# Four PSUM banks for the up products of the 32-expert layers, and the state-space phase's first norm moved into the layer ahead

## The diff under test

It has three parts. First, the up products of ffn0 turn through banks 2 to 5 in place of 2 and 3, and the wait before an up product becomes one for `h` of four slots before (five in the first four slots of a group, since the shared slot uses none). Second, the first norm of the state-space phase (statistics, powers, normalized rows, transposes, evacuation into `xT`) is issued by the engines in given slots of the last two groups of the ffn0 phase ahead, through the bank MISC and the buffer `xn`. Third, the first half's chain behind it is ordered otherwise: silu of the convolution comes before the gate's evacuation, the exponential of `A_log` sits behind the silus, and the low parts of B and C, the sum, `delta` and `du` are made on VectorE in place of GpSimd and ScalarE. Buffers move so that `xT` lies outside the ffn0 weights.

```diff
-            ("ms", [P, SUP], FP32), ("ms2", [P, SUP], FP32), ("xT", [P, SSM_K - 1 + NT], FP32),
+            ("ms", [P, SUP], FP32), ("ms2", [P, SUP], FP32), ("xn2", [P, 2, SUP, C], FP32),
...
+            def up_bank(self, par, q):
+                return banks[2 + (q % 4 if self.kind == 0 else (par * self.slots + q) % 3)]
+            def ups(self, q):
+                return 3 if self.kind == 1 else 4 if q >= 4 else 5
...
+        SSM_AHEAD = {"vector": {12: "stats0", 16: "stats1"}, "gpsimd": {13: "pow0", 17: "pow1"},
+                     "scalar": {15: "xn0", 21: "norm0", 22: "xn1", 25: "norm1"}, "tensor": {20: "norm0", 24: "norm1"}}
...
+                    if last and m.ahead and q in SSM_AHEAD[lane]:
+                        m.ahead(m, SSM_AHEAD[lane][q])
...
-                e.wait_ge(m_h, mm + (CREDIT - 1))
-                three(UB[b][:, :], 1, q, D["xh"][par][:, :], D["xl"][par][:, :], True, True).then_inc(m_up, 1)
+                if not isinstance(mm, int) or mm + CREDIT + 1 > m.ups(q):
+                    e.wait_ge(m_h, mm + (CREDIT + 1 - m.ups(q)))
+                three(m.up_bank(par, q)[:, :], 1, q, D["xh"][par][:, :], D["xl"][par][:, :], True, True).then_inc(m_up, 1)
...
+                    if m.ahead and isinstance(j, int) and j == NSUP - 1:
+                        e.wait_ge(s_evac, 2)
...
         SSM_FIRST = {
-            "tensor": ("norm", "c0", "c1", "g", "ts", "bc", "dt"),
-            "scalar": ("xn0", "xn1", "norm", "c0", "c1", "g", "silu", "ts", "bc", "dt", "exp", "ln", "mid"),
-            "vector": ("stats0", "stats1", "w"),
-            "gpsimd": ("pow0", "pow1", "rest", "low", "sum", "delta", "du")}
+            "tensor": ("c0", "c1", "g", "ts", "bc", "dt"),
+            "scalar": ("c0", "c1", "silu0", "g", "silu1", "neg", "ts", "bc", "dt", "exp", "ln"),
+            "vector": ("low", "w", "du"),
+            "gpsimd": ()}
...
+                elif what == "low":
+                    e.wait_ge(s_evac, product(0, "bc") + 1)
+                    V.tensor_tensor(D["r"][:, :], D["v0"][:, :], D["bc"][0:96, 0, :], ALU.subtract).then_inc(s_rest, 1)
+                    e.wait_ge(s_rest, 1)
+                    for j in (1, 2):
+                        last = V.tensor_copy(D["bc"][32 * j:32 * (j + 1), 0, :], D["r"][32 * j:32 * (j + 1), :])
+                    last.then_inc(s_mid, 1)
+                    e.wait_ge(s_mid, 1)
+                    V.tensor_tensor(D["bc"][64:96, 0, :], D["r"][64:96, :], D["bc"][64:96, 0, :], ALU.subtract).then_inc(s_low, 1)
+                elif what == "du":
+                    e.wait_ge(s_ln, 1)
+                    for blk in range(2):
+                        V.tensor_tensor(D["lz"][:, blk, :], D["zr"][:, blk, :], D["lz"][:, blk, :], ALU.add).then_inc(s_sum, 1)
+                    e.wait_ge(s_w, 1)
+                    for blk in range(2):
+                        e.wait_ge(s_sum, blk + 1)
+                        V.tensor_tensor(D["delta"][:, 0, blk, :], D["lz"][:, blk, :], D["ez"][:, blk, :],
+                                        ALU.subtract).then_inc(s_delta, 1)
+                    for blk in range(2):
+                        e.wait_ge(s_delta, blk + 1)
+                        V.tensor_tensor(D["du"][:, 0, blk, :], D["delta"][:, 0, blk, :], D["cv"][:, 0, blk, :],
+                                        ALU.mult).then_inc(s_du, 1)
...
+                elif what == "silu0":
+                    e.wait_ge(s_evac, product(0, "c1") + 1)
+                    S.activation(D["cv"][:, 0, :, :], D["cv"][:, 0, :, :], ACT.Silu).then_inc(s_silu, 1)
+                elif what == "silu1":
+                    e.wait_ge(s_evac, product(0, "g1") + 1)
+                    S.activation(D["gs"][:, 0, :, :], D["gs"][:, 0, :, :], ACT.Silu).then_inc(s_silu, 1)
+                elif what == "neg":
+                    S.preload_act_table(ACT.Exp)
+                    S.activation(D["negA"][:, :, :], ssm_A_log[:, :, :], ACT.Exp).then_inc(s_neg, 1)
...
-                    for u in range(2):
+                    for u in range(2) if c else (int(what[4]),):
                         e.wait_ge(xn_ready, c * 2 + u + ln0 + 1)
                         for k in range(SUP):
-                            last = T.transpose(PROD[u][:, k * P:(k + 1) * P], D["xn2"][:, u, k, :], ident[:, :])
+                            last = T.transpose((PROD[u] if c else MISC)[:, k * P:(k + 1) * P], D["xn2"][:, u, k, :] if c else xn[:, k, :],
+                                               ident[:, :])
```

More of the change, by code:

```diff
@@ L174, in build @@
             ("negA", [P, 2, SSM_N], FP32), ("last", [P, 2 * SSM_N], FP32))}
-        used = 4 * (2 * SUP + SSM_K - 1 + NT + 8 * W + 10 * W + W + 4 * SSM_N)
+        used = 4 * (2 * SUP + 2 * SUP * C + 8 * W + 10 * W + W + 4 * SSM_N)
         sb("ssm_pad", [P, (F0_BYTES - used) // 4], where=region)
@@ L179, in build @@
         ssm.update({n: sb("ssm_" + n, shape, dt, region) for n, shape, dt in (
-            ("ts", [SSM_R, W], FP32), ("r", [96, W], FP32), ("bc", [96, 2, W], BF16), ("xn2", [P, 2, SUP, C], FP32),
+            ("ts", [SSM_R, W], FP32), ("r", [96, W], FP32), ("bc", [96, 2, W], BF16),
             ("delta", [P, 2, 2, W], FP32), ("du", [P, 2, 2, W], FP32), ("bs", [P, 2, 2, W], FP32), ("dbu", [P, 6, W], FP32),
-            ("st", [P, 4, W], FP32), ("sc", [P, 4, W], FP32), ("yb", [P, 2, NT], FP32))})
+            ("st", [P, 4, W], FP32), ("sc", [P, 4, W], FP32), ("yb", [P, 2, NT], FP32), ("xT", [P, SSM_K - 1 + NT], FP32))})
         region.close()
@@ L511, in build @@
         m_zeros = sem("m_zeros")
-        GB, UB, YB, MISC = banks[0:2], banks[2:5], banks[6], banks[7]
+        GB, YB, MISC = banks[0:2], banks[6], banks[7]
         CREDIT = 2
@@ L521, in build, with __init__ @@
         class Mlp:
-            def __init__(self, kind, calls):
+            def __init__(self, kind, calls, ahead=None):
                 self.kind = kind
+                self.ahead = ahead
                 self.slots = SLOTS0 if kind == 0 else SLOTS1
@@ L527, in __init__ @@
                 self.steps = 5 if kind == 0 else 10
-                self.ups = 2 if kind == 0 else 3
                 self.per_row = 32 if kind == 0 else 16
@@ L736, in gated @@
                 slot, routed = par * m.slots + q, q < m.routed
-                bank = UB[slot % m.ups]
+                bank = m.up_bank(par, q)
                 e.wait_ge(m_silu, mm + (CREDIT + 1))
@@ L758, in weighted @@
                     e.wait_ge(m_hl, mm + (CREDIT + 1 - m.ring))
-                    nc.vector.tensor_tensor(D["h"][:, slot % m.ring, :], UB[slot % m.ups][:, :], D["wb"][:, q % WB_RING, :],
+                    nc.vector.tensor_tensor(D["h"][:, slot % m.ring, :], m.up_bank(par, q)[:, :], D["wb"][:, q % WB_RING, :],
                                             ALU.mult).then_inc(m_h, 1)
@@ L956, in up @@
             def up(par, j, q, mm, rr):
-                b = (par * m.slots + q) % m.ups
-                e.wait_ge(m_h, mm + (CREDIT + 1 - m.ups))
-                three(UB[b][:, :], 1, q, D["xh"][par][:, :], D["xl"][par][:, :], True, True).then_inc(m_up, 1)
+                e.wait_ge(m_h, mm + (CREDIT + 1 - m.ups(q)))
+                three(m.up_bank(par, q)[:, :], 1, q, D["xh"][par][:, :], D["xl"][par][:, :], True, True).then_inc(m_up, 1)
             def back(par, j, q, mm):
@@ L1587, in ssm_sync, with ssm_vector @@
                                 ).then_inc(s_bs[G % 2], 16)
-        def ssm_vector(e, ln0, opening):
+        def ssm_vector(e, ln0, opening, ahead=None):
             D = ssm
@@ L1595, in prep @@
                     i = c * 2 + int(what[-1])
+                    if ahead:
+                        e.wait_ge(m_nb, ahead[0].sup0 + NSUP)
                     e.wait_ge(s_nb, i)
                     ln_vector_stats(e, i + ln0, i, negate=True)
+                elif what == "low":
[20 more added lines that the diff above has]
+                                        ALU.mult).then_inc(s_du, 1)
                 elif what == "w":
@@ L1638, in back @@
                     V.tensor_tensor(D["sc"][:, u % RING, :], D["st"][:, u % RING, :], CBANK[:, :], ALU.mult).then_inc(s_mult, 1)
+            if ahead:
+                prep(ahead[1], 0)
+                return
             V.memset(D["xT"][:, 0:SSM_K - 1], 0.0).then_inc(s_const, 1)
@@ L1648, in ssm_vector, with ssm_pool @@
             prep("result", NB - 1)
-        def ssm_pool(e, ln0, opening):
+        def ssm_pool(e, ln0, opening, ahead=None):
             D = ssm
@@ L1656, in prep @@
                     i = c * 2 + int(what[-1])
-                    if i:
-                        e.wait_ge(xn_ready, i + ln0)
+                    e.wait_ge(xn_ready, i + ln0)
                     ln_pool(e, i + ln0)
@@ L1688, in prep @@
                     e.wait_ge(s_mid, c + 1)
[L1689 to L1692, removed]
+                    e.wait_ge(s_dbu, (c - 1) * UNITS + 2 * (12 + 2))
```

(43 more changed lines are left out.)

## The computation

```python
x = x + linear_attention(_layernorm(x))      # lin
x = x + L0_ffn(_layernorm(x))                # ffn0: 32 experts, hidden 64, top 8, and a shared one
x = x + rnn(_layernorm(x))                   # rnn
x = x + L0_ffn(_layernorm(x))                # ffn0 again
x = x + L1_attn_a(_layernorm(x))             # ssm: the state-space phase
x = x + L1_ffn(_layernorm(x))                # ffn1: 8 experts, hidden 128, top 2
x = x + mlstm(_layernorm(x))
x = x + L1_ffn(_layernorm(x))

# L0_ffn, for every expert e and token t
gate = silu(x @ Wg[e] + bg[e]);  up = x @ Wu[e] + bu[e]
out += w[t, e] * ((gate * up) @ Wd[e] + bd[e])

# L1_attn_a, on the layer norm's result
xn = x * rsqrt(mean(x * x) + 1e-6) * norm_scale
hidden, gate = split(xn @ in_w + in_b)
conv = silu(causal_conv4(hidden));  gate = silu(gate)
ts, B, C = split(conv @ xproj_w)
delta = softplus(ts @ dt_w + dt_b);  A = -exp(A_log)
state_t = exp(A * delta_t) * state + delta_t * B_t * conv_t     # a scan over the tokens
y_t = (state_t . C_t + D * conv_t) * gate_t;  result = y @ out_w + out_b
```

## The kernel as it stood

| | |
|---|---|
| time, median of 3 | 2238.34 us (2229.47 to 2243.45) |
| the profiled execution's own time | 2228.72 us |
| its span in the profile | 2227.0 us |
| mean granted TensorE clock | 0.921 |
| busy: TensorE, VectorE, ScalarE, GpSimd | 83%, 72%, 57%, 54% |
| first ffn0 phase, stretch 115 to 458 us | TensorE busy 317.51, VectorE 229.06 |
| second ffn0 phase, stretch 566 to 884 us | TensorE busy 297.53, VectorE 217.15 |
| border, stretch 884 to 950 us | TensorE busy 31.84, VectorE 10.01, clock 0.73 |
| rest of the state-space phase, 950 to 1490 us | TensorE busy 416.78, VectorE 496.80 |

### One profiled run, no edit

The page is one execution under the profiler, slowest core; times in us unless marked ns, Lnnn a source line. Parts: engine busy times, 40 slices in busy tenths (PEclk is TensorE's granted clock), DMA queues, the critical chain, the costliest instruction groups (busy, mean ns, idle before and its releaser), DMA issues. The chain is left out here.

```text
span 2227.0 us, 29218 instructions
## 1 busy us (share of the span) xinstructions
PE 1856.0 (83%) x8076; PEld 1235.6 (55%) x8076; DVE 1610.3 (72%) x3588; ACT 1260.9 (57%) x2285; POOL 1202.3 (54%) x1048
## 2 busy tenths in 40 slices
PE   7789999978899999477777887768888699978888
PEld 5667767745676777123333332336665265656666
DVE  6666676662666666179989999987888555656887
ACT  5356666632666666556566656536665433325665
POOL 1345555540455556278887878754555033433555
PEclk9789999967999999789999999899998799977999
DMA  6023333300333333012111212102221000002223
GB/s 160 1 92 106 101 98 107 112 10 0 102 108 99 101 105 101 20 50 74 57 67 58 67 57 75 59 28 85 88 84 49 1 1 1 1 1 67 82 82 114
DMA packets 82950, 148.82 MB, mean 67 GB/s; under 512 B 14983, under 2 KB 22404, under 8 KB 82820
## 3 DMA queue, kind: packets, MB, share of 16 engines
q1 hardware_dynamic: 82820, 147.32, 20.8%
HBM read 143.60 MB, written 3.67 MB: 66 GB/s over the span
## 5 line engine op out<-in xcount | busy, mean ns | idle before, releaser
L879 POOL TENSOR_TENSOR mlp_hl<-mlp_h,mlp_hh 128x512 fp32r<-128x512 f32 x416 | 536.4, 1291 | 444.7 <-ACT mlp_hh L825 436.2
L825 ACT ACTIVATE mlp_hh<-mlp_h 128x512 fp32r<-128x512 f32 x416 | 262.2, 630 | 242.7 <-PE bank L897 132.4
L895 PE MATMUL bank<-mlp_xh,f_hi 128*128 128x512 f32 x800 | 339.6, 424 | 61.4 <-DVE mlp_h L759 52.6
L1723 POOL TENSOR_TENSOR ssm_dbu<-ssm_du,ssm_bs 128x512 f32<-128x512 f32 x256 | 318.0, 1274 | 31.5 <-DVE ssm_st L1626 31.5
L747 DVE SCALAR_TENSOR_TENSOR bank<-bank,bu_sb,mlp_sil 128x512 f32<-128x512 f32 x256 | 193.8, 757 | 181.5 <-ACT mlp_sil L837 178.2
L897 PE MATMUL bank<-mlp_xh,f_lo 128*128 128x512 f32 x800 | 318.8, 399 | 0.0
L896 PE MATMUL bank<-mlp_xl,f_hi 128*128 128x512 f32 x800 | 318.2, 398 | 0.0
L759 DVE TENSOR_TENSOR mlp_h<-bank,mlp_wb 128x512 f32<-128x512 f32 x384 | 265.6, 692 | 22.3 <-DVE bank L747 6.9
L1904 PE MATMUL bank<-ssm_sc,ident 128*128 128x512 f32 x512 | 271.0, 655 | 1.0 <-DVE ssm_sc L1638 1.0
L1810 ACT ACTIVATE bank<-ssm_delta,ssm_negA 128x512 f32<-128x512 f32 x256 | 171.3, 688 | 144.1 <-DVE ssm_st L1626 138.7
L895 PEld LDWEIGHTS bank<-mlp_xh,f_hi 128*128 128x128 f32 x800 | 153.1, 191 | 131.4 <-DVE mlp_h L759 81.2
(11 more groups left out here) (418 smaller groups left out, 3426.6 us busy)
## 6 DMA issues: line engine op xcount, KB each, us to landing
mlp_wb<-mlp_rows SPq DMA_DIRECT2D x512, 128.0 KB, 2.9
ssm_bs<-ssm_rows SPq DMA_DIRECT2D x64, 512.0 KB, 3.6
mlp_wb<-mlp_rows SPq DMA_DIRECT2D x128, 256.0 KB, 3.1
X<-in_L_attn_a_x SPq DMA_DIRECT2D x4, 512.0 KB, 5.7
out<-X SPq DMA_DIRECT2D x8, 256.0 KB, 3.6
st<-in_L_ffn_w SPq DMA_DIRECT2D x3, 512.0 KB, 5.1
mlp_rows<-mlp_wT SPq DMA_DIRECT2D x16, 64.0 KB
ssm_cw<-in_L_attn_a_conv_w SPq DMA_DIRECT2D x1, 512.0 KB, 3.4
```

Of the source, the lines that this page charges most:

```text
L825: nc.scalar.activation(D["hh"][:, b, :], D["h"][:, b, :], ACT.Copy).then_inc(m_hh, 1)
L879: nc.gpsimd.tensor_tensor(D["hl"][:, b, :], D["h"][:, b, :], D["hh"][:, b, :].bitcast(FP32), ALU.subtract).then_inc(m_hl, 1)
L895: nc.tensor.matmul(dst, weights(k, q, 0), hi, start=start, stop=False)
L1723: G.tensor_tensor(D["dbu"][:, u % DBU_RING, :], D["du"][:, c % 2, blk, :], D["bs"][:, g % 2, n % GROUP, :], ALU.mult).then_inc(s_dbu, 1)
```

## On the chip

New time over old: 0.9856, so faster.

The changed kernel takes 2201.03 us (median of 4 runs, 2197.4 to 2213.92) against 2233.9 us of the kernel before in the same runs: ratio 0.9856, 95% interval 0.9825 to 0.9887, some 32 us less. The profiled execution of after takes 2197.4 us with a span of 2195.7 us, 31.3 us under the span of before.

A forecast was written before the change was run, and what follows sets the result against it. It took TensorE, waiting on VectorE's `h`, to pace ffn0, the border to be serial, and VectorE to carry the phase behind. 12 + 14.5 + 6 + 1.5 - 5, given as 29 to 32 us, from 2238 led to 2207 us, range 2191 to 2226.

The forecast's parts named there:

- The norm out of the border: Border from ffn0 to the state-space phase: with the norm already done, the convolution starts right after ffn0's last result, 14.5 us saved.
- Sum, `delta` and `du` on VectorE: Border, end of `lz` to first scan: 11.3 us shrinks to an estimated 5 to 5.5 us, 6 us saved.
- Reordered silus and the exponential's table: Border chain: reordered silus and an earlier exponential table may give 1 to 2 us.
- The banks: Both ffn0 phases: four banks end TensorE's wait for `h`, about 35 us; a good third comes back, 12 us.
- a part of the wait only changes its name: ffn0 phases: where VectorE is behind, the down product still waits for `hl`, made from the same late `h`.
- The norm's price in the layer ahead: ffn0's last groups: GpSimd's powers hold up `hl`, twice about 1.7 us, plus some transposes: 5 us lost.
- The strongest case against the forecast: Whole change: banks give nothing, inserted norm costs 10 us and stalls the tail: 2226 us; chance within 1% 0.23.

## Review

### Why the prediction was right

The prediction said 2207 us, 2191 to 2226; the kernel took 2201. The main cause of the gain is the border between the second 32-expert layer and the state-space phase: from the last addition into X to the first scan it went from 56.3 to 29.2 us, and nothing behind it gave that back (first to last scan 536.2 us before, 536.4 after). Moving its norm cost 6.9 us in the layer ahead, so some 20 us of it are left. With the up products put back into two banks, and all else of the change kept, the kernel still took 0.78% less than before. The second cause is the banks: alone they made the kernel 0.74% faster, 15 us in the two expert phases.

- **The norm out of the border: forecast 14.5 us, measured 14.5.** The gap from the last addition into X to the convolution's first product was 14.88 us of statistics, powers, rows and transposes in series, and 0.34 us afterwards.

- **Sum, `delta` and `du` on VectorE: forecast 6 us, measured 6.3.** From the end of `lz` (the logarithm in the softplus) to the scan 11.28 us became 4.95. The forecast gave this to the faster engine alone, and the trace shows two parts. A pair of 128x512 operations takes 2.48 us on GpSimd and 1.29 on VectorE: from the start of the sum to the scan 8.70 us became 4.93, 3.8 us less. The other 2.6 us are a wait: before, `lz` ended at 942.12 but the sum began at 944.70, since GpSimd's stream had the low parts of B and C ahead of it, which waited for copies by ScalarE that stand behind `lz`. In the changed kernel the low parts are made on VectorE before `lz` is there, and the sum starts 0.02 us behind it. No run takes the two parts alone. The Trainium skill ("GPSIMD Engine Reference", section "4.1 Engine selection") calls GpSimd about 2 times slower for elementwise operations of two inputs; this pair shows 1.9 times.

- **Reordered silus and the exponential's table: forecast 1 to 2 us, measured 6.5.** This term was mis-sized. From the convolution's last evacuation to the end of `lz` 20.45 us became 13.93. Three things lie in it. The product that makes ts starts 1.73 us after that evacuation in place of 4.42: silu of the convolution no longer stands behind the gate's evacuation and a table load of 1.28 us. The products of ts and of B and C then take 4.04 us in place of 6.53, from the start of the first to the start of the dt product: the granted clock in the stretch of these three products is 1.00 in place of 0.68, so all of it is at 2.4 GHz and not partly at 1.2. Ahead of it TensorE stood idle 0.54 us in place of 3.24. And the exponential follows without a load of its own, 1.34 us earlier. With the old order put back and the norm still moved, the stretch took 20.42 us, the clock was at 0.68 and the wait at 3.24 us again, so the order did it. How much the clock adds is not fixed: with the banks alone, where the old order and the 3.24 us wait stand too, the two products took 5.14 us at 0.81. The Trainium skill ("ScalarE: Activation LUTs", section "Table sets: the hidden batching unit") says that copy, relu and abs are in every table set; the trace agrees, as they run between the early load of the exponential's table and the exponential with no load in between.

- **The banks: forecast 12 us, measured 15.** Alone they took 7.4 and 7.8 us off the two phases. The step that a part of the wait only changes its name is shown: the largest stall of a group, 1.51 us for `h`, became 0.65 us for the routing's result and 0.2 us for `hl`, the low part of `h` that the down product needs. Over the second phase the 17.4 us for `h` went, but 12.0 us came up under other names: `hl` rose from 1.9 to 4.3, the routing from 1.6 to 4.6, the copy of the group's result from 1.3 to 2.7, and 5.2 are new for the shared slot's `h`, which the change leaves two slots deep at the gate product of slot 1. So 5.4 us of waiting are gone, a third as forecast, and TensorE's busy time fell by another 2.4 us (321.29 to 318.93), which the forecast did not have.

- **The norm's price in the layer ahead: forecast 5 us, measured 6.9** (347.4 to 354.3 us with two banks; with four 339.6 to 346.1, and 47.8 to 54.7 over the end of the phase, where the norm's work lies). The forecast let GpSimd's powers hold up `hl`, twice 1.7 us. In the changed kernel they held up ScalarE first: it waited 2.40 us in its stream for the powers, the copy of the group's result stood behind that, and TensorE stood idle 3.00 us, after which its granted clock was 0.64 for 4.8 us; `hl` came late once, by 0.49 us. The forecast had neither the way through ScalarE nor the clock. With ScalarE's piece moved two slots back this wait and the slow stretch behind it went, but then `hl` came late by 1.07 and 1.90 us, as forecast, the last 4.7 us of the layer ran at a granted clock of 0.50, and the phase was only 1.2 us shorter. The waits name GpSimd's chain of powers by either way, 3.5 of the 6.9 us in the changed kernel; no run takes the powers off GpSimd, so its share with the clock's is read from the trace and not shown by an experiment.

The closeness of 2207 to 2201 is in part luck. The forecast's terms sum to 29 us, and it stands 31 us under its 2238; the "to 32" has no term behind it. Measured apart, the terms come to 14.5 + 6.3 + 6.5 + 15.2 - 6.9 = 35.6 us, with the order 5 us and the banks 3 us more than forecast and the price 2 us more. The times show 32 to 33 us; what makes the difference of some 3 us is not settled, and stretches that nothing touched differ by as much from one execution to the next. And the kernel before came out at 2233.9 us in the runs beside the change, 4.4 us under the 2238.3 that the forecast started from. The strongest case against the forecast, that the banks give nothing and the norm costs 10 us, did not come: both were measured apart, at 15 us gained and 6.9 us lost.

### What to carry to other kernels

Where a phase begins with a serial chain, count it from the last result of the phase ahead to the first instruction of the new phase's bottleneck: work that needs only early results can go into the end of the phase ahead, and its price is what it does to the engine that sets that phase's pace, here 6.9 us paid for 14.5. Ask this of every engine that gets a piece: here a piece on ScalarE that waited for GpSimd held up an unrelated copy behind it, and through it TensorE. On a serial chain, look at each table load, each engine choice, each wait of TensorE's and what stands ahead in each engine's stream: here the order of a few ScalarE steps was worth as much (6.5 us) as moving six operations to a faster engine and clearing the way ahead of them (6.3 us). Deeper buffering removes a wait only up to the next one in the same stream, so follow the late value to all its readers, and look for what else was hidden behind the wait, before crediting all of it.

### What the runs showed of the hardware

A short wait of TensorE can cost more than itself, but not every time. In the three kernels with the state-space phase's first chain in its old order it stood idle 3.24 us ahead of the product that makes ts, and over the three small products behind it the granted clock was 0.68 (the kernel before), 0.68 (the change with the old order put back) and 0.81 (the banks alone). In the three with the new order it stood idle 0.54 us there, and the clock was 1.00 each time. After the 3.00 us stall in the expert layer it was 0.64 for 4.8 us.

Waits of under 1 us did not settle it either way. At the end of the second 32-expert layer the changed kernel had waits of 0.78, 0.90 and 0.28 us at a granted clock of 1.00; with ScalarE's normalized rows two slots later the clock was 0.50 from 880.8 us on, behind waits of 0.77 and 0.89. In the kernels with the norm moved, the convolution behind that layer came out at 0.80, 0.80, 1.00 and 0.72 (the changed kernel, two banks, the old order, the later rows), with TensorE's work in the same order ahead of it, and took 8.64, 8.64, 6.94 and 9.54 us. So a border of 0.34 us still leaves the clock open, by more than 2 us.

A table load of ScalarE costs about 1.3 us and no more where the engine has work waiting: in the kernel before the operation ahead ended at 923.58, the load ran from 923.59 for 1.28 us, and the silu behind it started at 924.89. The Trainium skill ("ScalarE: Activation LUTs", section "What ACT_TABLE_LOAD costs") gives about 2.66 us for a switch, with a drain; here the measurement decides, and no drain shows.
